# Expert results gated per slot and scattered to their tokens, with plain loads and batch statistics behind

### What does this kernel compute?

```python
N_EXPERTS, TOPK = 8, 2
x = hidden_states.reshape(-1, h)                 # 1088 tokens x 192
probs = jax.nn.softmax(x @ Wr + br, axis=-1)
topk_w, topk_i = jax.lax.top_k(probs, TOPK)
topk_w = topk_w / jnp.sum(topk_w, axis=-1, keepdims=True)
out = jnp.zeros_like(x)
for e in range(N_EXPERTS):
    w = jnp.sum(jnp.where(topk_i == e, topk_w, 0.0), axis=-1)
    he = jax.nn.gelu(x @ Wfc[e] + bfc[e], approximate=True) @ Wproj[e] + bproj[e]
    out = out + w[:, None] * he
...
h = _layernorm(h + ffn(h), axis=-1)              # (x - mean) / sqrt(var + 1e-05)
```

### Which lines change?

The two gates and a destination now travel with each row: a row in the slot list is 194 wide, and its last two elements are the row of the result list to which it goes (two times the token, plus 0 or 1) and its gate. ScalarE copies the token rows twice, once for each of the two slots. Slots that no token fills have a destination behind the 2176 used rows, written ahead by a small DMA. In the loop VectorE copies gate and destination out of the loaded rows, scales the result by the gate as it leaves PSUM, and GpSimd scatters the 128 rows to their tokens with an indirect DMA, tile by tile. The copy of the destination, just ahead of the copy of the features, waits for the scatter of four tiles before. After the loop four plain DMAs load the results in token order. VectorE adds them, takes mean and variance from batch statistics, and subtracts and scales in one pass a tile; four DMAs store the output in place of nine.

```diff
             sp.wait_ge(zero_set, 1)
-            sp.dma_start(scratch["slots"].rearrange("(n p) e -> p n e", p=P),
-                         zero[:].rearrange("p (n e) -> p n e", n=1).to_broadcast([P, NT, E]))\
+            empty = scratch["slots"].rearrange("(n p) e -> p n e", p=P)
+            sp.dma_start(empty[:, :, 0:E], zero[:].rearrange("p (n e) -> p n e", n=1).to_broadcast([P, NT, E]))\
                 .then_inc(tables_in, 16)
-            sp.wait_ge(tables_in, 16 * (len(tables) + 1))
+            sp.wait_ge(weights_in, 16 * len(loads))
+            sp.dma_start(empty[:, :, E:], blank[:]).then_inc(tables_in, 16)
+            sp.wait_ge(tables_in, 16 * (len(tables) + 2))
...
+    token = np.arange(TILES)[None] * P + np.arange(P)[:, None]
+    out["dest"] = np.ascontiguousarray((2 * token[:, :, None] + np.arange(2)).astype(np.float32))
+    blank = np.zeros((P, NT, 2), np.float32)
+    blank[:, :, 0] = 2 * T + np.arange(SLOTS).reshape(NT, P).T
+    out["blank"] = blank
...
+    full = T // P
+    pieces = [(t, min(t + TG, full), P) for t in range(0, full, TG)] + [(full, TILES, T - full * P)]
+    assert TILES == full + 1 and full % TG
...
-            def store(j, i):
-                at = bass.ds(j, 1) if not isinstance(j, int) else slice(j, j + 1)
-                dst = scratch["results"].rearrange("(n p) e -> n p e", p=P)[at]
-                sp.dma_start(dst.rearrange("a p e -> (a p) e"), result[:, i]).then_inc(y_out[i], 16)
...
-                    sp.wait_ge(proj_copied, done)
-                    store(j, i)
             for i in range(XT):
-                sp.wait_ge(proj_copied, NT - XT + i + 1)
-                store(NT - XT + i, i)
+                sp.wait_ge(y_out[i], 16 * (NT // XT))
+            for t0, t1, r in pieces:
+                src = scratch["results"][2 * t0 * P:2 * (t0 * P + (t1 - t0) * r)]
+                sp.dma_start(results[0:r, t0:t1].rearrange("p t k e -> p t (k e)"),
+                             src.rearrange("(t p k) e -> p t (k e)", p=r, k=2)).then_inc(y_in[t0 // TG], 16)
             rows_out = out.rearrange("b s e -> (b s) e")
-            for t in range(TILES):
-                if t % TG == 0:
-                    sp.wait_ge(out_ready, t // TG + 1)
-                sp.dma_start(rows_out[t * P:t * P + tile_rows[t]], acc[0:tile_rows[t], t]).then_inc(out_left, 16)
-            sp.wait_ge(out_left, 16 * TILES)
+            for t0, t1, r in pieces:
+                sp.wait_ge(out_ready, t0 // TG + 1)
+                sp.dma_start(rows_out[t0 * P:t0 * P + (t1 - t0) * r].rearrange("(t p) e -> p t e", p=r),
+                             acc[0:r, t0:t1]).then_inc(out_left, 16)
+            sp.wait_ge(out_left, 16 * len(pieces))
...
-                        rows[0:r, t], None).then_inc(scattered, 16)
-            for i in range(XT):
-                pool.wait_ge(y_out[i], 16 * (NT // XT))
-            for t in range(TILES):
-                r = tile_rows[t]
-                for k in range(2):
-                    nc.gpsimd.indirect_dma_start(
-                        results[0:r, t, k], None, scratch["results"],
-                        bass.IndirectOffsetOnAxis(ap=slots[0:r, k, t:t + 1], axis=0))\
-                        .then_inc(y_in[t // TG], 16)
+                        send[0:r, t, k], None).then_inc(scattered, 16)
+            for j in range(NT):
+                i = j % XT
+                pool.wait_ge(slot_read, j + 1)
+                pool.wait_ge(proj_copied, j + 1)
+                nc.gpsimd.indirect_dma_start(
+                    scratch["results"], bass.IndirectOffsetOnAxis(ap=slot_dest[:, i:i + 1], axis=0),
+                    result[:, i], None).then_inc(y_out[i], 16)
...
-                nc.scalar.copy(rows[:, t], bank[2 + t % 2][:, 0:E]).then_inc(rows_copied, 1)
+                for k in range(2):
+                    ins = nc.scalar.copy(send[:, t, k, 0:E], bank[2 + t % 2][:, 0:E])
+                ins.then_inc(rows_copied, 1)
...
+            V_.tensor_copy(send[:, :, :, E], tables["dest"][:])
+            V_.tensor_copy(send[:, :, :, E + 1].rearrange("p t k -> p k t"), stat[:, 4:6])
...
-                V_.tensor_tensor(acc[:, t], bank[6 + t % 2][:, 0:E], rows[:, t], ALU.add).then_inc(based, 1)
-
-            def copy_features(j, q, peeled):
+                V_.tensor_tensor(acc[:, t], bank[6 + t % 2][:, 0:E], send[:, t, 0, 0:E], ALU.add).then_inc(based, 1)
+
+            def copy_features(j, i, peeled):
+                q = i % 2
                 dve.wait_ge(feat_mm, j + 1)
+                if not (isinstance(j, int) and j < XT):
+                    dve.wait_ge(y_out[i], 4 * (j - i))
+                V_.tensor_copy(slot_gate[:, i:i + 1], slot_rows[:, i, E + 1:])
+                V_.tensor_copy(slot_dest[:, i:i + 1], slot_rows[:, i, E:E + 1]).then_inc(slot_read, 1)
                 if not peeled:
                     dve.wait_ge(fc_mm, 2 * (j - 1))
                 V_.tensor_copy(features[:, q].rearrange("p h n -> p (h n)"), bank[q][0:EH, 0:2 * P])\
                     .then_inc(feat_copied, 1)
 
-            def copy_result(j, i, peeled):
+            def copy_result(j, i):
                 dve.wait_ge(proj_mm, j + 1)
-                if not peeled:
-                    dve.wait_ge(y_out[i], 4 * (j - i))
-                V_.tensor_copy(result[:, i], bank[6 + i % 2][:, 0:E]).then_inc(proj_copied, 1)
+                dve.wait_ge(slot_read, j + 1)
+                V_.tensor_scalar(result[:, i], bank[6 + i % 2][:, 0:E], slot_gate[:, i:i + 1], None, ALU.mult)\
+                    .then_inc(proj_copied, 1)
 
             for j in range(2 * XT):
-                copy_features(j, j % 2, j < 2)
+                copy_features(j, j % XT, j < 2)
                 if j >= 2:
-                    copy_result(j - 2, (j - 2) % XT, j - 2 < XT)
+                    copy_result(j - 2, (j - 2) % XT)
             with dve.Fori(2, NT // XT) as k:
                 for i in range(XT):
-                    copy_features(k * XT + i, i % 2, False)
-                    copy_result(k * XT + i - 2, (i - 2) % XT, False)
+                    copy_features(k * XT + i, i, False)
+                    copy_result(k * XT + i - 2, (i - 2) % XT)
             for j in (NT - 2, NT - 1):
-                copy_result(j, j % XT, False)
+                copy_result(j, j % XT)
 
             for g in range(TILES // TG):
-                ts = slice(g * TG, (g + 1) * TG)
-                a = acc[:, ts]
-                wide = lambda v: spread(v[:, ts], TG, E)
-                dve.wait_ge(y_in[g], 32 * TG)
-                for t in range(g * TG, (g + 1) * TG):
-                    r = tile_rows[t]
-                    for k in range(2):
-                        n = 2 * t + k
-                        if k:
-                            dve.wait_ge(added, n)
-                        ins = V_.scalar_tensor_tensor(out=acc[0:r, t], in0=results[0:r, t, k],
-                                                      scalar=stat[0:r, 4 + k, t:t + 1], in1=acc[0:r, t],
-                                                      op0=ALU.mult, op1=ALU.add)
-                        ins.then_inc(added, 1)
-                dve.wait_ge(added, 2 * TG * (g + 1))
-                then(V_.tensor_reduce(stat[:, 9, ts], a, AXX, ALU.add))
-                then(V_.tensor_scalar(stat[:, 9, ts], stat[:, 9, ts], 1.0 / E, None, ALU.mult))
-                then(V_.tensor_tensor(a, a, wide(stat[:, 9]), ALU.subtract))
-                then(V_.tensor_tensor(square[:], a, a, ALU.mult))
-                then(V_.tensor_reduce(stat[:, 8, ts], square[:], AXX, ALU.add))
-                v = stat[:, 8, ts]
-                V_.tensor_scalar(v, v, 1.0 / E, EPS, ALU.mult, ALU.add).then_inc(std_in, 1)
+                tiles = range(g * TG, (g + 1) * TG)
+                dve.wait_ge(y_in[g], 16 * sum(t0 // TG == g for t0, t1, r in pieces))
+                for k in range(2):
+                    for t in tiles:
+                        a = acc[0:tile_rows[t], t]
+                        ins = V_.tensor_tensor(a, a, results[0:tile_rows[t], t, k], ALU.add)
+                    then(ins)
+                for t in tiles:
+                    ins = V_.bn_stats(moments[:, t], acc[:, t])
+                then(ins)
+                for t in tiles:
+                    ins = V_.bn_aggr(mean_var[:, t], moments[:, t])
+                then(ins)
+                v = mean_var[:, tiles.start:tiles.stop, 1]
+                V_.tensor_scalar(v, v, EPS, None, ALU.add).then_inc(std_in, 1)
                 dve.wait_ge(std_done, g + 1)
                 then(V_.reciprocal(v, v))
-                V_.tensor_tensor(a, a, wide(stat[:, 8]), ALU.mult).then_inc(out_ready, 1)
+                for t in tiles:
+                    ins = V_.tensor_scalar(acc[:, t], acc[:, t], mean_var[:, t, 0:1], mean_var[:, t, 1:2],
+                                           ALU.subtract, ALU.mult)
+                ins.then_inc(out_ready, 1)
...
```

(29 more changed lines are left out.)

### What did one profiled run look like?

How to read it: one execution, slowest core, us unless ns; L and a number is a source line. 1 busy time by engine, 2 the same in 40 slices (tenths; PEclk the granted TensorE clock), 3 DMA queues, 4 the chain that set the end, 5 groups by cost and what they waited for, 6 DMA issues and landing times. The chain is left out here.

```text
span 1455.8 us, 53723 instructions
## 1 busy us (share of the span) xinstructions
PE 1291.2 (89%) x22275; PEld 1247.9 (86%) x22275; DVE 894.2 (61%) x1514; ACT 481.2 (33%) x1134; POOL 343.3 (24%) x384
## 2 busy tenths in 40 slices
PE   7999999999999999999999990099999799659990
PEld 6899999999999999999999990099999687459990
DVE  1589889898888989898888980001111775501115
ACT  1233434343333434343343430034433321113330
POOL 0021211212121121212121120377775000310004
PEclk9999999999999999999999995589999876559995
DMA  8677777999866999767899739765554000339962
GB/s 292 241 261 267 277 271 277 271 290 323 300 246 239 306 302 306 272 249 257 285 321 306 264 118 165 162 211 158 158 158 129 1 1 1 99 109 278 274 198 69
DMA packets 195174, 317.15 MB, mean 218 GB/s; under 512 B 136968, under 2 KB 153148, under 8 KB 170556
## 3 DMA queue, kind: packets, MB, share of 16 engines
q1 hardware_dynamic: 183740, 283.35, 60.9%
q0 software_dynamic: 11392, 33.24, 7.9%
HBM read 277.22 MB, written 39.32 MB: 217 GB/s over the span
## 5 line engine op out<-in xcount | busy, mean ns | idle before, releaser
L313 PE MATMUL rows<-ktab,fold_y 128*64 128x98 f32 x12288 | 556.3, 247 | 0.0
L313 PEld LDWEIGHTS rows<-ktab,fold_y 128*64 128x64 f32 x12288 | 534.7, 136 | 0.3 <-issue 0.2
L496 POOL TENSOR_TENSOR power<-token_rows 98x196 f32<-98x196 f32 x192 | 163.9, 853 | 714.1 <-ACT token_rows L449 714.1
L351 PE MATMUL cols<-ktab,fold_x 128*64 128x98 f32 (+1 forms) x6144 | 297.8, 248 | 0.8 <-issue 0.7
L351 PEld LDWEIGHTS cols<-ktab,fold_x 128*64 128x64 f32 (+1 forms) x6144 | 272.1, 124 | 13.4 <-issue 13.4
L385 DVE TENSOR_TENSOR fold_x<-rows,high 128x392 f32<-128x392 f32 x384 | 199.3, 561 | 81.5 <-PE rows L313 75.4
L370 DVE TENSOR_TENSOR fold_y<-image 128x1024 f32<-128x1024 f32 x192 | 233.2, 1215 | 22.8 <-DMA image<-in_x 22.8
L374 DVE TENSOR_TENSOR fold_y<-image 128x1024 f32<-128x1024 f32 x192 | 233.0, 1213 | 0.0
L441 ACT COPY second<-cols 98x196 f32<-98x196 f32 x192 | 61.9, 322 | 405.2 <-PE cols L351 405.2
L652 PE MATMUL bank<-weight,by_sign 128*128 128x192 f32 x864 | 162.1, 346 | 19.6 <-ACT by_sign L850 19.6
L652 PEld LDWEIGHTS bank<-weight,by_sign 128*128 128x128 f32 x864 | 156.9, 264 | 20.3 <-issue 18.2
(11 more groups left out here) (148 smaller groups left out, 779.2 us busy)
## 6 DMA issues: line engine op xcount, KB each, us to landing
image<-in_x SPq DMA_DIRECT2D x192, 1024.0 KB, 5.7
power<-mags SPq DMA_DIRECT2D x28, 514.5 KB
power<-mags SPq DMA_DIRECT2D x56, 257.2 KB
w_fc<-in_w_fc SPq DMA_DIRECT2D x24, 576.0 KB, 4.3
w_proj<-in_w_proj SPq DMA_DIRECT2D x24, 576.0 KB, 5.9
weight<-in_tok_w SPq DMA_DIRECT2D x12, 432.0 KB, 5.4
low<-left_cols SPq DMA_DIRECT2D x192, 4.6 KB
low<-left_rows SPq DMA_DIRECT2D x192, 4.6 KB
```

The costliest lines, as they stand in the source:

```text
L313: mm = nc.tensor.matmul(parity(rows_ps[i][h][m:m + MH, j * U:(j + 1) * U], g), fold_y[:, i, 2 * g + a, q * P + m:q * P + m + MH], ktab[:, ...
L351: mm = nc.tensor.matmul(parity(cols_ps[slot][m:high, t * U:(t + 1) * U], g), fold_x[:, i, 2 * g + a, t * V + m:t * V + high], ktab[:, 2 * ...
L496: ins = nc.gpsimd.tensor_tensor(power2[:, i].rearrange("p (w v) -> p w v", w=2), squares[:, i, :, 0:V], squares[:, i, ::-1, V:U], ALU.add)
```

### What were the times without the change?

| | |
|---|---|
| time before, median of 3 runs (range) | 1461.25 us (1454.81 to 1462.16) |
| the profiled execution, its own time | 1457.66 us |
| its span, granted TensorE clock | 1455.8 us, 0.922 |
| PE busy, share of the span | 1291.2 us, 89% |
| DVE busy | 894.2 us, 61% |
| ACT busy | 481.2 us, 33% |
| POOL busy | 343.3 us, 24% |
| gathers of the tail (L1221), from 1418 us on | x18, 999 ns each |
| VectorE's gated additions of the tail (L1447), 128x192 | x16, 419 ns each |
| VectorE's passes over a group (L1452, L1454, L1455, L1456, L1461), 128x576 | 753 to 758 ns each |
| row copies of ScalarE (L1312), 128x192 | x9, 316 ns each |
| expert weights (L1165, L1166, L1167), issue to landing beside the loop | 4.2, 4.7 and 5.7 us |

### What was expected?

Expert loop bound by TensorE, 5.07 us a tile, then a serial tail of 37.6 us. The tail falls to 31.4, about 6 saved; the loop gives back a little, net about 5: 1461.25 becomes 1456 us, 8 in 10 between 1448 and 1466.

### Did it help?

Change in run time: -0.87%.

| | before | after |
|---|---|---|
| median of 5 runs each (range) | 1458.63 us (1454.81 to 1462.16) | 1445.91 us (1443.19 to 1447.93) |
| ratio, 95% interval | | 0.9913 [0.9885, 0.9941] |
| span of the profiled execution, granted clock | 1455.8 us, 0.922 | 1445.4 us, 0.924 |
| last result ready to the end of the span | 37.6 us | 24.0 us |

A forecast was written before the change was run, and what follows sets the result against it.

The forecast's parts named there:

- 22 us of gathers: In the tail before the change: 18 gathers issued one after another by GpSimd, about 22 us, which go.
- the statistics of two groups: In the tail: the first two groups' statistics hid under the gathers and no longer hide after the change.
- The strongest case against: In the expert loop: scattered rows landing in 10 us stall each four-tile round by 2 us or more; kernel about 1470.
- the sum of the tail: From the last result to the end: scatter, first load, three groups' statistics and stores make 31.4 us, against 37.6 before.
- last scatter, from the result ready to landed: Start of the tail: about 1.2 us to issue the last scatter (0.97 and a wake), then 3.5 to land.
- first plain load, until the first addition: In the tail after the scatter: 4.5 us for the first plain load of 590 KB.
- statistics of three groups: In the tail, on VectorE: three groups one behind another at an estimated 6.3 us each, so 19 us.
- last stores: At the end of the tail: 3.2 us of output stores, as before the change.
- the allowance for the small steps of a group: Within the 6.3 us of one group's statistics in the tail: the share for small steps, beside additions, batch statistics and scalings.
- The small terms: In the loop: two copies ahead of features cost 0.3 us each in two tiles; two more delay the placement by 0.3.

### Why the direction was right and the size was wrong

**The main cause.** The forecast was a gain of 5 us, 1456 us with a range down to 1448; the kernel took 1445.91 us, 12.7 less than before. The gain lies in the tail behind the last expert result: 37.6 us before (38.4 in a second profile), 24.0 after (23.8 in a second one). What the change takes out there is GpSimd's serial issue of 18 gathers. With only these gathers put back in place of the four plain loads, the kernel took 1457.66 us, 11.8 more than the changed kernel's 1445.85 in the same session, and its tail 35.9 us. That is shown by a run, not argued. The gain takes both halves of the change, though: with the plain loads kept and the five-pass statistics of before put back, the kernel took 1452.34 us, 4.4 below the kernel before (1456.71 us in that session), with a ratio of 0.9958 [0.9915, 1.0001].

**What was right.** The prediction said that 22 us of gathers go, that the statistics of two groups come out from under them, and that VectorE then works through three groups one behind the other. The trace shows just this: one wait of 7.2 us for data, then 14.0 us of VectorE. That the groups count three times was tested too: with the old five-pass statistics a group takes 6.6 us instead of 4.7, and the kernel 6.5 us more. The strongest case against, that scatters beside the weight loads land too late and stall the loop, did not come: they landed in 5.1 us (median of 24, at most 6.6) where about 8 were allowed, and a tile still takes 5.07 us.

**The step that failed: the sizes in the sum of the tail.** The prediction summed 31.4 us; measured were 24.0:

| term | predicted | measured |
|---|---|---|
| last scatter, from the result ready to landed | 1.2 + 3.5 | 3.1 |
| first plain load, until the first addition | 4.5 | 4.1 |
| statistics of three groups | 19 | 14.0 |
| last stores | 3.2 | 2.75 |

The largest part is VectorE's, 6.3 us predicted for a group and 4.7 measured. About 1 us of the difference is the allowance for the small steps of a group (aggregates, addition of epsilon, root, reciprocal and the gaps between them), set at 2.0 us and measured at 1.1. The other 0.6 us is overlap. Twelve operations were priced at 0.35 to 0.37 us each, which is about what the profile of the kernel after shows as the duration of one (343 to 374 ns in the median). But operations that do not wait for one another overlap: the additions last 351 ns each, and three of them take 0.91 us, so they start some 0.28 us apart. So 12 operations took 3.7 us in place of about 4.3. The Trainium skill's page "VectorE: DVE Perf Modes", section "The TRN2 errata — SBUF-src ops pay a fixed extra latency per instruction", gives a float32 addition of N elements as (N+151)/0.96 ns, 357 ns for 192 by this estimate. The trace agrees for one (351 ns); for three in a row without a wait it shows 910 ns, not 1071.

The scatter was counted twice. The landing in the profile is counted from the start of GpSimd's issue, so 0.97 us of issue lie inside its 2.33 us; and 3.5 was taken between a row scatter that landed behind 17 others (4.80 us) and a gather (2.43 us), while the last result scatter has the queues to itself, as that gather had.

**What the prediction did not see.** Far ahead of the expert phase the change costs 3 to 5 us. The slot list is filled with zeros during the token phase; its rows are now 776 bytes apart, no longer 768, and an eight-byte store of 3072 pairs follows. From the phase's first load to its last multiplication the kernel before took 209.3 and 209.4 us, the changed one 214.7 and 213.2, and two variants of it with both stores in this place 212.5 and 212.7. With the eight-byte store alone moved behind the gathers of that phase it took still 212.8 us, with both stores moved 207.9. The last two differ in the place of the zero store, so it is the zero store in its new shape that holds up the first gathers, and the eight-byte store is not needed for it. From 4 to 8 us behind the start of the zeros the DMA engines moved 171 GB/s in the changed kernel, and 169 with the eight-byte store moved away, where the kernel before had 357; in the first 4 us all three moved 266 to 270.

The Trainium skill's page "DMA: Bandwidth & Descriptors", section "How a descriptor splits into AXI transactions", says that a descriptor which does not start on a multiple of 256 bytes costs extra beats. The 768-byte rows at a pitch of 776 lose that alignment, and the lower rate goes the same way. By an estimate from the beats of 32 bytes on that page of the Trainium skill, such a row costs at most 32 beats in place of 24, a third more. The trace shows less than half the rate, and no loss in the first 4 us, so this would be a part of the reason at most. No run here changed the alignment alone: why the store slows down stays open.

**The small terms.** The placement was to come 0.3 us later because of two copies on VectorE, and ScalarE's doubled copies were to stay out of the way. It came 0.5 us later, but TensorE's turning of the rows, which waits for ScalarE's copies, was the reason: 8.57 us in place of 8.07, while VectorE from there to the placement took the same 6.7 us. Ahead of the first tile's features the two copies cost 0.1 us and not 0.3, again because they overlap.

**The sum.** The tail gives 13.6 us, the token phase takes 3 to 5 back and the placement 0.5. That is 8 to 10 us by the profiles, at the lower end of the measured interval of 8.6 to 16.8 us (0.9941 to 0.9885 of 1458.63) and a little under the 10.9 us between the medians when both kernels were run again (1456.71 and 1445.85). The first profiles also show 4.8 us gained up to the last result of the expert loop. They are not put down to the change: TensorE's clock came back to 2.4 GHz about 16 us after the loop's first instruction in one profile of the kernel before and about 6 us after it in the other, and the stretch took 174.1 and 168.9 us, against 169.3 in the changed kernel.

### What carries over to other kernels?

When work that hid under a serial issue is set free, its length counts once for every group, so price it closely: add up the small steps one by one instead of allowing a round sum for them, and take the spacing of instructions that do not wait for each other, not the duration of one. Count a DMA's issue and landing from one mark. And look where a changed layout in DRAM is written or cleared, in phases far from the one that is changed: two more numbers a row cost 3 to 5 us there, a quarter to two fifths of what the tail gave.

### What did the runs show of the hardware that was not expected?

- A store of 2304 KB of zeros with rows 776 bytes apart ran beside gathers at 169 to 171 GB/s from 4 to 8 us behind its start, where rows 768 bytes apart had 357 GB/s, and the second copy of gathered rows came 8.9 to 9.7 us behind the first instead of 5.9.
- The same instructions of the attention part took 115.7 us at a granted clock of 0.74 and 123.9 us at 0.69 in two executions of one program. In the expert loop the clock was back at 2.4 GHz some 16 us after the first instruction in one and some 6 us after it in the other, and the stretch up to the last result took 174.1 and 168.9 us.
- Two one-element copies on VectorE of 0.15 and 0.14 us started 0.07 us apart, and three additions of 192 elements, 0.35 us each, took 0.91 us together.
